# A folded linear layer on one core: four blocks of 128 rows and eight units of 64, stores in seven parts, the last results in two halves

### Which function is being tuned?

```python
dW = einsum('i,ijk->jk', scale * wscale, wq.astype(f32)) + dot(scale, wzp.astype(f32))
W  = weight + dW                  # wq (32, 1024, 1024) int32, weight (1024, 1024) f32
db = einsum('i,ij->j', scale * bscale, bq.astype(f32)) + dot(scale, bzp.astype(f32))
b  = bias + db
out = x + einsum('bsi,oi->bso', x, W) + b      # x (32, 64, 1024) f32
```

### What was edited?

`V`, the number of units of 64 columns, goes from 6 to 8, and with it the number of blocks of 128 from 5 to 4, so that 32 tiles of 2 MB and 64 of 1 MB are read in place of 40 and 48. The large store of all columns but the last 128 becomes four stores, by quarters of the rows: quarters 2 and 1 up to those columns, quarter 3 up to the last 64 columns when the last unit but one is done, and quarter 0 with all its columns when its last results are there. Three small stores follow; the last has 64 columns of quarter 3. The last quarter's product is moved by ScalarE in two halves, each turned back by itself into `turn`; VectorE takes the first half and ScalarE the second.

```diff
--- before.py
+++ after.py
@@ -14,7 +14,7 @@
 G = P // F
 R = 4
 H = P // 2
-V = 6
+V = 8
 LATE = 4
 BANK = 512
 BIG = 4
@@ -112,6 +112,8 @@
         yT_ready = sem("yT_ready")
         y_turned = sem("y_turned")
         banks_free = sem("banks_free")
+        final_back = sem("final_back")
+        final_taken = sem("final_taken")
         stored = sem("stored")
 
         block = ctx.enter_context(nc.Block())
@@ -214,6 +216,16 @@
 
         def last_turned(q):
             return acc[:, last_bank(q), 0:BANK // 2].rearrange("p (t h o) -> p t h o", h=2, o=H)
+
+
+        def final_half(of, s):
+            return of[:, s * P:(s + 1) * P]
+
+        def final_turned(s):
+            return turn[:, s, 0:P].rearrange("p (h o) -> p h o", h=2)
+
+        def final_y(s):
+            return y[:, (Q - 1) * QT:, OUT - H:OUT].rearrange("p (h t) o -> p t h o", h=2)[:, s, :, :]
 
         def last_y(q):
             return y[:, q * QT:(q + 1) * QT, OUT - H:OUT].rearrange("p (h t) o -> p t h o", h=2)
@@ -268,14 +280,29 @@
                     sp.wait_ge(summed, TILES + v * NF + 1)
                     load_stage(v + 1)
 
+            def store(q, start, stop):
+                sp.dma_start(out_rows[:, q * QT:(q + 1) * QT, start:stop],
+                             y[:, q * QT:(q + 1) * QT, start:stop]).then_inc(stored, 16)
+
 
             sp.wait_ge(banks_free, BANKS + (V - 2) * PAIRS)
-            sp.dma_start(out_rows[:, :, 0:OUT - P], y[:, :, 0:OUT - P]).then_inc(stored, 16)
-            for q in range(Q):
-                sp.wait_ge(banks_free, BANKS + (V - 1) * PAIRS + q + 1)
-                sp.dma_start(out_rows[:, q * QT:(q + 1) * QT, OUT - P:],
-                             y[:, q * QT:(q + 1) * QT, OUT - P:]).then_inc(stored, 16)
-            sp.wait_ge(stored, 16 * (1 + Q))
+            store(2, 0, OUT - P)
+            store(1, 0, OUT - P)
+
+            sp.wait_ge(banks_free, BANKS + (V - 1) * PAIRS)
+            store(3, 0, OUT - H)
+
+            sp.wait_ge(banks_free, BANKS + (V - 1) * PAIRS + 1)
+            store(0, 0, OUT)
+            sp.wait_ge(banks_free, BANKS + (V - 1) * PAIRS + 2)
+            store(1, OUT - P, OUT)
+            sp.wait_ge(banks_free, BANKS + (V - 1) * PAIRS + 3)
+            store(2, OUT - P, OUT)
+
+            sp.wait_ge(banks_free, BANKS + (V - 1) * PAIRS + 4)
+            sp.wait_ge(final_taken, 1)
+            store(3, OUT - H, OUT)
+            sp.wait_ge(stored, 7 * 16)
 
         @block.gpsimd
         def _(pool):
@@ -391,9 +418,15 @@
             dve.wait_ge(w_turned, HALVES + V + 1)
             nc.vector.tensor_copy(last_WT(1), last_w_turned(1)).then_inc(half_ready, 1)
 
-            for q in range(Q):
+            def take_last(q):
                 dve.wait_ge(y_turned, BANKS + (V - 1) * PAIRS + q + 1)
                 nc.vector.tensor_copy(last_y(q), last_turned(q)).then_inc(banks_free, 1)
+
+            take_last(0)
+            take_last(1)
+            take_last(2)
+            dve.wait_ge(final_back, 1)
+            nc.vector.tensor_copy(final_y(0), final_turned(0)).then_inc(banks_free, 1)
 
         @block.tensor
         def _(pe):
@@ -611,7 +644,12 @@
                 mm.then_inc(bank_done, 1)
                 if q:
                     back(q - 1)
-            back(Q - 1)
+
+            pe.wait_ge(WT_ready, HALVES + V)
+            pe.wait_ge(half_folded, 1)
+            for s in range(2):
+                pe.wait_ge(yT_ready, BANKS + (V - 1) * PAIRS + Q + s)
+                nc.tensor.transpose(turn[:, s, 0:P], final_half(last_yT(Q - 1), s), ident[:, :]).then_inc(final_back, 1)
 
         @block.scalar
         def _(act):
@@ -729,8 +767,12 @@
 
                 act.wait_ge(y_turned, BANKS + ((V - 1) * PAIRS + q - 1 if q >= 2 else (V - 2) * PAIRS + q + 1))
                 act.wait_ge(bank_done, BANKS + (V - 1) * PAIRS + q + 1)
-                nc.scalar.activation(last_yT(q), acc[:, last_bank(q), 0:BANK // 2], ACT.Identity,
-                                     bias=b_col[:, BLOCKS + V - 1:BLOCKS + V]).then_inc(yT_ready, 1)
+                for s in range(1 if q + 1 < Q else 2):
+                    part = slice(s * P, (s + 1) * P) if q + 1 == Q else slice(0, BANK // 2)
+                    nc.scalar.activation(last_yT(q)[:, part], acc[:, last_bank(q), part], ACT.Identity,
+                                         bias=b_col[:, BLOCKS + V - 1:BLOCKS + V]).then_inc(yT_ready, 1)
+            act.wait_ge(final_back, 2)
+            nc.scalar.copy(final_y(1), final_turned(1)).then_inc(final_taken, 1)
 
 
 # ---- launch: one core; inputs and outputs as the reference has them ----
```

### What does the profiler show before the change?

The page is one execution under the profiler, slowest core; times in us unless marked ns, Lnnn a source line. Parts: engine busy times, 40 slices in busy tenths (PEclk is TensorE's granted clock), DMA queues, the critical chain, the costliest instruction groups (busy, mean ns, idle before and its releaser), DMA issues.

```text
span 374.4 us, 3386 instructions
## 1 busy us (share of the span) xinstructions
PE 318.0 (85%) x1404; PEld 150.0 (40%) x1404; DVE 286.3 (76%) x111; ACT 78.2 (21%) x114; POOL 30.2 (8%) x30
## 2 busy tenths in 40 slices
PE   0980195599969996899959999999999999989996
PEld 0870192144424442344324443444433333333463
DVE  1104999598968799697959899999998989889701
ACT  1682000211122111302221112311212122121211
POOL 1000000004000300011000411000202020100000
PEclk9997555599999999899969999999999999999999
DMA  8999999999999999999999999999999999999995
GB/s 313 434 431 425 427 431 429 422 428 435 424 425 431 425 426 425 435 422 422 429 432 418 429 427 420 419 422 422 421 418 422 422 420 424 418 421 420 417 416 169
DMA packets 18601, 155.54 MB, mean 415 GB/s; under 512 B 1753, under 2 KB 3929, under 8 KB 6618
## 3 DMA queue, kind: packets, MB, share of 16 engines
q1 hardware_dynamic: 18288, 154.67, 98.7%
q10 hardware_dynamic: 298, 0.66, 0.4%
HBM read 146.94 MB, written 8.39 MB: 415 GB/s over the span
## 4 chain that ended last, share of the span: by engine, by line
DMA 59%; DVE 30%; PE 7%; issue 1%; POOL 1%; SPq 1%; DVEq 0%; ACT 0%; ACTq 0%
DMA ring<-_itok_Bx4096x_dram 56%; DVE y L360 14%; DVE ring L377 14%; PE acc L608 4%; DMA ring<-in_L_cond_weight_dram 3%; PE turn L449 2%; DVE y L355 1%; PE turn L516 1%; POOL ring L298 0%; SPq L240 0%; POOL ring L304 0%; SPq L246 0%; PE acc L595 0%; PE acc L499 0%; ACT wgt L732 0%
## 5 line engine op out<-in xcount | busy, mean ns | idle before, releaser
L360 DVE SCALAR_TENSOR_TENSOR y<-ring,coef_f,y 128x4096 f32<-128x4096 int32 x35 | 157.0, 4484 | 18.1 <-DMA ring<-_itok_Bx4096x_dram 17.4
L545 PE MATMUL acc<-xT,WT 128*128 128x512 f32 x320 | 140.3, 594 | 2.5 <-ACT WT L651 2.5
L377 DVE SCALAR_TENSOR_TENSOR ring<-ring,coef_f 128x2048 f32<-128x2048 int32 x47 | 110.5, 2354 | 9.3 <-DMA ring<-_itok_Bx4096x_dram 5.0
L545 PEld LDWEIGHTS acc<-xT,WT 128*128 128x128 f32 x320 | 59.6, 190 | 74.0 <-issue 74.0
L574 PE MATMUL acc<-xT,wgt 128*64 128x512 f32 x192 | 42.3, 595 | 0.3 <-ACT wgt L676 0.3
L659 ACT ACTIVATE yT<-acc,b_col 128x512 f32<-128x512 f32 x20 | 13.7, 687 | 127.1 <-PE acc L466 95.4
L355 DVE TENSOR_SCALAR y<-ring,coef_f 128x4096 f32<-128x4096 int32 x5 | 11.8, 2353 | 27.5 <-DMA ring<-_itok_Bx4096x_dram 14.5
L449 PE MATMUL turn<-y,fold 128*32 128x512 f32 x80 | 14.5, 860 | 19.1 <-DVE y L360 19.1
L296 POOL TENSOR_TENSOR wgt<-wgt,ident 128x128 f32<-128x128 f32 x5 | 15.0, 3000 | 193.7 <-DMA wgt<-in_L_cond_weight_dram 193.7
L574 PE MATMUL acc<-xT,WT 128*64 128x512 f32 x128 | 28.1, 594 | 0.0
L413 PE MATMUL turn<-ident,y 128*128 128x128 f32 x128 | 17.3, 293 | 10.7 <-DMA y<-in_x_dram 9.7
(11 more groups left out here) (71 smaller groups left out, 159.5 us busy)
## 6 DMA issues: line engine op xcount, KB each, us to landing
ring<-_itok_Bx4096x_dram SPq DMA_DIRECT2D x40, 2048.0 KB, 15.1
ring<-_itok_Bx4096x_dram SPq DMA_DIRECT2D x48, 1024.0 KB, 10.1
y<-in_x_dram SPq DMA_DIRECT2D x4, 2048.0 KB, 15.6
out_dram<-y SPq DMA_DIRECT2D x1, 7168.0 KB, 25.2
wgt<-in_L_cond_weight_dram SPq DMA_DIRECT2D x4, 512.0 KB, 15.7
ring<-in_L_cond_weight_dram SPq DMA_DIRECT2D x6, 256.0 KB, 10.1
out_dram<-y SPq DMA_DIRECT2D x4, 256.0 KB, 2.9
wgt<-in_L_cond_weight_dram ACTq DMA_DIRECT2D x1, 512.0 KB, 12.8
```

Of the source, the lines that this page charges most:

```text
L360: nc.vector.scalar_tensor_tensor(out=block_W, in0=parted(big_tile(t)), scalar=coef_f[:, i:i + 1], in1=block_W, op0=ALU.mult, op1=ALU.add). ...
L377: nc.vector.scalar_tensor_tensor(out=part, in0=small_tile(s), scalar=coef_f[:, i:i + 1], in1=part if i else stage[:, :], op0=ALU.mult, op1 ...
L545: mm = nc.tensor.matmul(acc[:, q, :], block_WT()[:, k, :], xT[:, k, q * BANK:(q + 1) * BANK], start=(k == 0), stop=(k == KT - 1))
```

### What were the times without the change?

| | |
|---|---|
| time, median of 3 runs | 376.02 us (376.01 to 376.24) |
| profiled execution, its own time | 376.25 us |
| span of the profiled execution | 374.4 us |
| DMA | 155.54 MB, 415 GB/s over the span |
| PE busy | 318.0 us (85%) |
| DVE busy | 286.3 us (76%) |
| ACT busy | 78.2 us (21%) |
| POOL busy | 30.2 us (8%) |
| mean granted TensorE clock | 0.926 |

### Did it help?

About level: a run takes 0.12% more time than it did.

The changed kernel takes 376.52 us (median of 22 runs, 376.20 to 377.08) where the kernel before took 376.05 us (22 runs, 375.75 to 376.38). The ratio is 1.0012, with a 95% interval of 1.0007 to 1.0018: 0.47 us slower, less than the bound of 0.2% and clear of zero. The profiled execution took 376.42 us, with a span of 374.6 us.

What follows compares the result with a forecast made beforehand. The prediction took the DMA engines to bound the kernel where the change acts. Loading 0.8 us later less 0.4 us from the tail made 0.4 us more, 376.4 us, with a range of 375.2 to 377.5.

Steps and rivals of the forecast that it cites:

- no change: Whole kernel: 376.4 us, the same time by the bound of 0.2%; chance 0.47.
- smaller last store: End of the kernel: the last store gets 128 KB where it had 256 KB, estimated 0.3 us less.
- the loading: Loads: 17.3 MB go from blocks at 428 GB/s to units at 420, so the last load lands 0.8 us later.
- the tail: End of the kernel: the last quarter in halves and the last store of 128 KB give back 0.4 us.
- Nothing else of the block is on the path: Block given up for units: apart from its loads landing 0.8 us later, it adds nothing to the time.
- the halves: Last quarter: the first half's turning lies under the second half's move, estimated 0.1 us saved.
- The large store in four parts: Stores before the last small ones: the split is off the path; 0.8 MB more, 2 us at 420 GB/s, still fits.
- The rival: Units: TensorE sets their pace; folding and turning twice adds 1.5 us, giving 377.5 us; chance of slower 0.35.

### Why was the prediction right, and where its terms were off?

The forecast was 376.4 us, no change by a bound of 0.2%, within 375.2 to 377.5. Measured were 376.52 us, 0.12% more than before. The main cause of the loss is that the tiles of a unit are read in runs of 8 KB where those of a block are read in runs of 16 KB, on DMA engines that are full all the time (runs of 8 KB: each partition gets one stretch of 8 KB of contiguous bytes). With six units as before and each of the blocks' tiles loaded by two DMAs in runs of 8 KB, the blocks moved at 421 GB/s in place of 426, and the kernel was 3.02 us slower, 0.60 us for each of its five blocks; with as many DMAs, one into the even and one into the odd partitions, but runs of 16 KB it took 376.02 us against 376.00. The change gives up one block, and its smaller last store takes about 0.3 us off again.

The agreement of the sum is in part luck. The forecast had 0.8 us for the loading less 0.4 us for the tail; both terms were too large, by 0.2 and by 0.1 us as worked out below, and the two errors have opposite signs in the sum.

- The loading term was put at 0.8 us, for the 17.3 MB of one block, from two rates (428 and 420 GB/s) read off single stretches. The usual rates are 426 to 427 and 421 GB/s, by which these bytes lose 0.6 us; one block in shorter runs cost 0.60 us; and VectorE took up the last tile but one 0.64 us later in four traces with eight units than in four with six (349.20 against 348.56 us in the mean, each group spread over 0.3 us). The mechanism was right and the size a third too large.
- "Nothing else of the block is on the path" is the step that may be incomplete. Eight units with the old stores and the old tail cost 0.93 us, not 0.60, but the interval (0.56 to 1.3 us) also allows the other 0.3 us to be nothing. A part of it may be TensorE's clock: with two units more TensorE has worked off its backlog, waits up to 4.8 us for tiles and is granted 0.60 to 0.71 of full speed in the stretches of 5 us around and behind the wait, an average of its levels of 1.2 and 2.4 GHz. In the profiled execution with eight units and the old tail such a stretch made the matmuls of the last unit but one end 0.6 us after all but the last tile of the last unit had been summed, and the last folding waited for them. In the profiled execution of the change it cost nothing: the last folding began 0.14 us after that sum, as in the kernel before. How often the first case occurs was not shown.
- The tail was put at 0.4 us less: 0.1 for the halves, 0.3 for the smaller last store. The stores alone and the whole new tail both gained 0.29 us (between a gain of 0.64 and a loss of 0.04), and the traces place it between the last result and the end of the span, 2.98 us before and 2.61 us with the stores alone. The store's part was right. The halves had the last result ready 0.11 us sooner and gained nothing that could be measured; SyncE issued the last store only 0.05 us sooner, 0.65 us behind the store before it.
- The large store in four parts was called free, and it was: its last part, of 2 MB, landed 6.5 us after its issue at 363.40 us, 1.4 us before the last two small stores were issued. The forecast had reckoned with 0.8 MB more ahead of the small stores; the four parts hold 7,552 KB where the one store held 7,168 KB, 0.4 MB more.
- The rival, in which TensorE sets the pace of the units, was wrong for this change, although TensorE was busy for 24.80 of 25 us: it was working off the blocks' backlog. In the kernel before itself it waited 1.29 us for tiles ahead of the last unit but one, and with eight units it waited 4.84 us one unit earlier. The rival came true when 3.6 us of matmuls were added to each late unit: eight units with the old tail then took 378.79 us, and the whole change 378.61 us.

The sum of the parts run alone, +0.93 and -0.29, is 0.64 us; the change itself measured 0.47 us (0.26 to 0.68), which agrees within the intervals.

### What carries over to other kernels?

Where the DMA engines are full from end to end, every other gain is measured against their rate, so read that rate for each kind of transfer before trading one kind for another; here halving the length of the runs cost 1.4% of the rate, doubling the number of DMAs nothing. An engine that is busy all the time may be working off a backlog: give it the time and it begins to wait, and for TensorE waiting can have a price of its own in clock (a folding of 1.06 us took 1.94 us behind a wait of 4.8 us). Shortening the last computation need not shorten the kernel: look also at when the queue issues the last store, here 0.05 us sooner for a result that was ready 0.11 us sooner.

### What did the runs show of the hardware?

DMAs that fill 64 partitions in a row moved 224 GB/s, with all 16 engines' share at 1.01, and the same bytes into the even and the odd partitions moved 426 GB/s. The Trainium skill, in "SBUF — State Buffer", section "Door 1: The DMA port swizzle", says that the rate depends on how many of SBUF's 16 ports the partitions reach, and that partitions 0 to 63 reach only 8, for about 218 GB/s; the trace nearly agrees, with 224. By the same map the even partitions reach all 16, and that agrees too.

Runs of 8 KB are slower than runs of 16 KB even at this length: 421 against 427 GB/s. The Trainium skill, in "DMA: Bandwidth & Descriptors", section "Why small descriptors are slow (HBM only)", gives each packet about 3 cycles on top of one for every 32 bytes. By that, as an estimate, 8 KB runs would lose 0.6% against 16 KB, and the runs here lose 1.4%, so that overhead explains less than half of the loss.

Four fp32 matmuls of 128 x 512 with 128 columns of weights took 3.63 us at the full clock, 0.91 us each. The units' matmuls, which go in pairs of 64 columns, come to 13.95 us for 32, 0.44 us each.
